# One kernel on eight cores: the last attention pair's maxima share a double bank, and the steps between attention and the experts change order

## The chip, the cores and the metric

The kernel runs on all 8 cores of one Trainium2 chip. Each core takes one of eight sequences (512 tokens by 128 channels) and talks to no other core. The time is that of the slowest core, in device microseconds (us); the median of 3 runs is 170.63 us (169.6 to 170.91). Engine names: PE is TensorE (its weight loads are shown as PEld), DVE is VectorE, ACT is ScalarE, POOL is GpSimd, and SP is the engine that issues the DMAs.

## The reference

```python
x = data                                    # (8, 512, 128), float32
x = x + attn(layernorm(x))                  # 16 heads of 64
x = x + moe(layernorm(x))

def attn(x):
    q, k, v = split(x @ W_qkv + b_qkv)      # 3 x 1024 columns, 16 heads
    p = softmax(q @ k.T / 8)                # per head, 512 x 512
    return (p @ v) @ W_out + b_out

def moe(x):                                 # 8 experts of width 256, top 2 of them, and one shared
    logits = x @ gate_w.T
    idx = top_k(logits + beta, 2)
    c = scatter(sigmoid(logits[idx]))       # weights by expert, not normalised
    h = silu(x @ gate_proj[e]) * (x @ up_proj[e])
    return sum_e c[:, e] * (h @ down_proj[e]) + shared(x)
```

## The kernel before

All of a core's work is one hand-written program: each engine has a list of instructions in a fixed order, and semaphores alone tie the lists together. Nothing plans or reorders it. A wait holds everything behind it on its own engine.

Float32 values go through PE as two parts, a rounded one ("high") and the remainder ("low"). `split3` (L185) makes each product of three matmuls: high by high, high by low, low by high. Mostly ACT writes the high part out of PSUM, and DVE or POOL subtracts it for the low one.

**Attention** goes through eight pairs of heads (u = 0 to 7). For a pair, PE projects queries and keys (`pe_qk`), multiplies the high parts alone for the row maxima (`pe_max`, four pieces j = 0 to 3, each filling a double bank of PSUM), DVE reduces each piece (`dve_max`, L750), PE transposes the maxima (`pe_mt`), DVE writes them as a row (`dve_mr`, L761), and SP sends the row by DMA into the operand of the scores (`put_m`, L874). SP has sent queries and keys before that (`put`, L866 to L870, four DMAs for each head). PE makes the scores in four pieces (`pe_scores`, L420 and L421), ACT takes each piece's exponential twice (L697 in float32, L698 in float16), POOL or DVE subtracts (`p_low`, L711), and PE multiplies with the values (`pe_pv`, L432 to L434). DVE normalises (`dve_norm`, L769 and L772), PE transposes (`pe_ot`, L451), and `pe_y` projects to the output. The pairs overlap: while pair u's scores are made, the maxima of pair u + 1 and the values of pair u - 1 are worked on.

PSUM holds two double banks for the scores and two others, `ox_pair` (halves `o_bank` and `x_bank`) and `qk_pair` (halves `qv_bank` and `k_bank`). `max_pair` says which one takes which piece of the maxima; before, they alternate. `o_bank` also takes the products with the values, `x_bank` the projections. `pe_unit_first`, `pe_unit`, `pe_unit_last` and `pe_tail` are PE's order for pair 0, pairs 1 to 5, pair 6, and pair 7; `dve_unit_first`, `dve_unit_last` and so on are DVE's.

**Between attention and the experts** `pe_tail` adds the residual by tokens (`pe_tail_x2`, L621), DVE takes mean and variance of it (L202, L207), normalises (L220), PE transposes (`ln_transpose`, L226), ACT and DVE write high and low parts of the result `xT` (L231, L235, L239), half by half of the 512 tokens. Meanwhile PE makes the last projection into `x_bank`, for which POOL writes the high part (L1091, semaphore `s_osp` at 1) and the low part (L1093, `s_osp` at 2). `keep_warm` (L341) is a number of transposes whose result nobody reads.

**The experts** are n = 0 (shared) and 1 to 8. PE makes `up_gate` and `up_value` for the halves k = 0, 1 of the width (L186 to L188), ACT the silu (L1269), DVE scales it by the routing weight (`scaled`, L1163, for n > 0) and multiplies with the values (`product`, L1169), ACT copies the high part (`h_high`, L966), POOL subtracts (`h_low`, L972), and PE projects down into `y_bank` one expert later (`down_half`, L944 to L946). `bcast` (L895) is a matmul that spreads an expert's routing weights over the partitions. The router itself: PE makes the logits of the two halves (`logits`), ACT a tanh (L1262), DVE a chain of small operations that each wait for the one before (L1135 to L1156), PE transposes the weights (L935), DVE copies them (L1178). `late_low` (L273 on DVE) subtracts the low parts of the weights of experts 6 to 8, half a weight after each of the first six routed experts.

## Time and profile before

| | |
|---|---|
| median of 3 runs | 170.63 us (169.6 to 170.91) |
| the profiled execution | 171.12 us |
| its span on the slowest core (core 1) | 169.3 us |
| spans of the eight cores | 167.3, 169.3, 169.3, 167.0, 167.3, 167.4, 167.3, 167.5 us |
| mean granted clock | 0.997 to 1.000 |
| PE busy | 159.6 us (94%), 1414 instructions |
| DVE busy | 119.5 us (71%), 207 |
| ACT busy | 118.7 us (70%), 167 |
| POOL busy | 117.0 us (69%), 83 |

The span runs from the first to the last instruction of a core. The busy time of an engine is the time in which it executes; idle time of an engine that does not set the pace costs nothing. Matmuls are pipelined, so a PE that is busy all the time may still issue at less than its best pace: the distance between two starts tells that, not the duration of one. All times below are on core 1, from the start of its span.

### The profile page before, as it was taken

To read this page: it belongs to the slowest core of one execution; us is meant where nothing else is said; L and a number is where in the kernel's file an instruction comes from. 1 tells how busy PE (TensorE), PEld (TensorE's weight loads), DVE (VectorE), ACT (ScalarE), POOL (GpSimd) and SP (SyncE) were. 2 spreads that over 40 slices of the span, in tenths; PEclk is the share of its full clock that TensorE was granted. 3 is DMA by queue.
4 is the path that set the end of the run, shared out by engine and by line. 5 is a ranking of instruction groups with operands and counts; after the bars stand their busy time and mean duration, and the time that the engine had idled before them with its cause. 6 is when DMAs were issued, how large, how long until landed. Compare 5 with 4: busy or idle time off the path is not lost.

```text
span 169.3 us, 3694 instructions; the slowest of 8 cores (167.0 to 169.3 us)
## 1 busy us (share of the span) xinstructions
PE 159.6 (94%) x1414; PEld 121.7 (72%) x1414; DVE 119.5 (71%) x207; ACT 118.7 (70%) x167; POOL 117.0 (69%) x83
## 2 busy tenths in 40 slices
PE   6798999899999999999999899999897999999993
PEld 6575677678668578668667488977685877777762
DVE  6527776668768766976877936555846999899674
ACT  3447797799988998989979976982635556465570
POOL 5109995996898999997997559793404456666662
PEclk9999999999999999999999999999999999999999
DMA  6890396493495595793893996200000000000001
GB/s 73 244 306 1 73 217 180 90 214 72 119 227 127 140 208 128 183 206 81 207 217 71 226 220 183 100 0 6 0 0 2 0 0 4 0 0 0 0 0 62
DMA packets 7489, 17.72 MB, mean 105 GB/s; under 512 B 1272, under 2 KB 2096, under 8 KB 7472
## 3 DMA queue, kind: packets, MB, share of 16 engines
q1 hardware_dynamic: 7472, 17.49, 43.0%
q8 instruction: 11, 0.18, 0.4%
q14 instruction: 6, 0.05, 0.1%
HBM read 6.18 MB, written 0.26 MB: 38 GB/s over the span
## 4 chain that ended last, share of the span: by engine, by line
PE 72%; DVE 9%; ACT 5%; SPq 4%; DMA 4%; issue 3%; POOL 2%; DVEq 0%; ACTq 0%
PE scores L420 8%; PE scores L421 6%; PE scores L186 5%; PE scores L188 5%; PE scores L187 5%; PE ox_bank L186 4%; PE ox_bank L432 3%; PE ox_bank L944 3%; PE ox_bank L376 3%; PE ox_bank L433 3%; PE ox_bank L434 3%; PE ox_bank L187 2%; PE ox_bank L188 2%; DMA xn<-x 2%; PE ox_bank L945 2%
## 5 line engine op out<-in xcount | busy, mean ns | idle before, releaser
L711 POOL TENSOR_TENSOR prob<-e,prob 128x1024 f16<-128x1024 f32 x29 | 62.1, 2145 | 13.4 <-ACT prob L698 13.0
L697 ACT ACTIVATE e<-scores 128x1024 f32<-128x1024 f32 x31 | 31.8, 1025 | 8.4 <-PE scores L421 4.5
L972 POOL TENSOR_TENSOR qk<-prob,qk 128x512 fp32r<-128x512 f32 x16 | 20.7, 1294 | 22.5 <-ACT qk L966 22.5
L698 ACT ACTIVATE prob<-scores 128x1024 f16<-128x1024 f32 x31 | 31.8, 1025 | 0.0
L420 PE MATMUL scores<-qk 128*128 128x512 f32 (+1 forms) x64 | 25.4, 405 | 0.2 <-DMA qk<-m_row 0.2
L421 PE MATMUL scores<-qk 65*128 65x512 f32 (+1 forms) x64 | 23.1, 369 | 0.0
L432 PE MATMUL ox_bank<-v_hl,prob 128*128 128x65 f16 x224 | 22.8, 193 | 0.2 <-DVE mx L750 0.2
L433 PE MATMUL ox_bank<-v_hl,prob 128*128 128x64 f16 x224 | 22.7, 195 | 0.0
L434 PE MATMUL ox_bank<-v_hl,prob 128*128 128x65 f16 x224 | 22.6, 192 | 0.0
L432 PEld LDWEIGHTS ox_bank<-v_hl,prob 128*128 128x128 f16 x224 | 20.5, 96 | 2.6 <-DVE mx L750 1.5
L750 DVE TENSOR_REDUCE mx<-ox_bank 128x2 f32<-128x1024 f32 x14 | 17.2, 1225 | 5.5 <-PE ox_bank L376 5.0
L433 PEld LDWEIGHTS ox_bank<-v_hl,prob 128*128 128x128 f16 x224 | 20.7, 97 | 0.1
L434 PEld LDWEIGHTS ox_bank<-v_hl,prob 128*128 128x128 f16 x224 | 20.8, 99 | 0.0
L1269 ACT ACTIVATE e<-scores 128x512 f32<-128x512 f32 x18 | 10.8, 598 | 12.6 <-PE scores L188 12.6
L750 DVE TENSOR_REDUCE mx<-qk_bank 128x2 f32<-128x1024 f32 x14 | 17.1, 1220 | 2.6 <-PE qk_bank L376 2.6
L420 PEld LDWEIGHTS scores<-qk 128*128 128x128 f32 x64 | 12.1, 189 | 6.6 <-issue 5.4
L186 PE MATMUL scores<-xT,w_exp 128*128 128x512 f32 x36 | 14.5, 402 | 0.8 <-DVE prob L1169 0.8
L188 PE MATMUL scores<-xT,w_exp 128*128 128x512 f32 x36 | 14.1, 391 | 0.0
L187 PE MATMUL scores<-xT,w_exp 128*128 128x512 f32 x36 | 14.1, 391 | 0.0
L1163 DVE TENSOR_TENSOR e<-qk_bank,e 128x512 f32<-128x512 f32 x16 | 11.0, 686 | 3.9 <-ACT e L1269 3.0
L421 PEld LDWEIGHTS scores<-qk 65*128 65x128 f32 x64 | 12.2, 190 | 1.2
L1169 DVE TENSOR_TENSOR prob<-scores,e 128x512 f32<-128x512 f32 x17 | 11.7, 691 | 1.4
(220 smaller groups left out, 386.0 us busy)
## 6 DMA issues: line engine op xcount, KB each, us to landing
qk<-nat SPq DMA_DIRECT2D x14, 384.0 KB, 4.0
qk<-nat SPq DMA_DIRECT2D x42, 128.0 KB, 3.9
raw<-experts SPq DMA_DIRECT2D x9, 384.0 KB, 3.6
raw<-wv SPq DMA_DIRECT2D x1, 512.0 KB, 6.2
raw<-wqk SPq DMA_DIRECT2D x1, 512.0 KB, 7.8
raw<-wo SPq DMA_DIRECT2D x1, 512.0 KB, 8.6
xn<-x SPq DMA_DIRECT2D x2, 128.0 KB, 3.2
raw<-wqk SPq DMA_DIRECT2D x1, 256.0 KB, 6.7
```

The lines of the kernel that those rows point to most:

```text
L186: pe.matmul(out_ap, sta_hi, mov_hi, start=start, stop=False)
L187: pe.matmul(out_ap, sta_hi, mov_lo, start=False, stop=False)
L188: return pe.matmul(out_ap, sta_lo, mov_hi, start=False, stop=stop)
L420: pe.matmul(dst, k1[:, u % 2, h, ts], q1[:, u % 2, h, qs], start=True, stop=False)
L421: last = pe.matmul(dst, k2[0:R, u % 2, h, ts], q2[0:R, u % 2, h, qs], start=False, stop=True)
L432: pe.matmul(dst, hi, v[:, 0:HD + 1], start=(t == 0), stop=False)
L433: pe.matmul(dst[:, 0:HD], hi, v[:, HD + 1:], start=False, stop=False)
L434: last = pe.matmul(dst, lo, v[:, 0:HD + 1], start=False, stop=(t == KT - 1))
L697: act.activation(e32[:, i % 2, :], s_bank[i % 2][:, :], ACT.Exp, scale=SCALE)
L698: act.activation(prob_at(u, i, 0), by_tile(u, s_bank[i % 2][:, :]), ACT.Exp, scale=SCALE).then_inc(s_exp, 1)
L711: eng.tensor_tensor(prob_at(u, i, 1), by_tile(u, e32[:, i % 2, :]), prob_at(u, i, 0), ALU.subtract).then_inc(lows, 1)
L750: dve.reduce_max(out, max_pair(u, j)[:, :].rearrange("p (b k) -> p b k", b=2), AX.X).then_inc(s_mx, 1)
```

## The change

There are four groups of edits.

In pair 0, ACT and DVE take the values' third chunk (`act_vh`, `dve_vl`) between the query's part and the key's part of pair 2, and DVE normalises pair 0's first head before the key's low part.

In pair 6's stretch (`pe_unit_last`), pieces 1, 2 and 3 of pair 7's maxima all go to `qk_pair` and piece 0 alone to `ox_pair`. PE makes the first scores before piece 1, the values of pair 5 before piece 2 instead of after piece 3, puts the maxima's transpose into the middle of pair 6's values, and makes the first kept projection (`pe_y(pe, KEPT)`) before pair 7's first scores. DVE normalises pair 5 between pieces 1 and 2.

Before the experts, PE starts the last projection on the high part alone and finishes it with the low part between the transposes; 13 warm-up transposes become 10. ACT copies the first half of `xT` ahead of its table load, and DVE the second half; they had it the other way round. The shared expert gets an order of its own (`up_first`): half of the first gate, the second half's logits, the other half of the gate.

In the router and the experts, DVE makes the shared expert's first product in the middle of the router's chain; PE transposes the routing weights after the second gate of expert 1 and not before it, and broadcasts after expert 1's matmuls and not among them; POOL waits for the end of the router's chain before its first subtraction; from the second routed expert on, ACT copies the high part of the expert before (`h_high(act, n - 1, 1)`) ahead of the silu.

```diff
@@ -171,3 +171,3 @@
         s_gs, s_lg, s_rt, s_sg, s_cz = sems("gate_split logits route_step route_exp c_zeros")
-        s_ct, s_cx = sems("c_transposed c_by_expert")
+        s_rw, s_ct, s_cx = sems("router_weights c_transposed c_by_expert")
         s_oc, s_osp = sems("o_by_channels o_split")
@@ -233,7 +233,7 @@
         def xT_high_vector(dve):
-            dve.wait_ge(s_tr, 3)
-            dve.tensor_copy(xT_hi[:, HALF[0]], xT_bank[2][:, 0:H]).then_inc(s_xv, 1)
+            dve.wait_ge(s_tr, 4)
+            dve.tensor_copy(xT_hi[:, HALF[1]], xT_bank[3][:, 0:H]).then_inc(s_xv, 1)
 
         def xT_low(dve, g):
-            dve.wait_ge(s_xv, 1) if g == 2 else dve.wait_ge(s_xh, min(g, 2) + 1)
+            dve.wait_ge(s_xv, 1) if g == 3 else dve.wait_ge(s_xh, g + 1)
             dve.tensor_tensor(xT_lo[:, HALF[g % 2]], xT_bank[g][:, 0:H],
@@ -309,3 +309,3 @@
                 return (s_bank[0], s_bank[1], qk_pair, qk_pair)[j]
-            return (ox_pair, qk_pair)[j % 2]
+            return ox_pair if j == 0 or (j == 2 and u < LAST) else qk_pair
 
@@ -563,20 +563,21 @@
             pe_max_early(pe, u, v)
-            pe_max_second(pe, v)
             pe_scores(pe, u, 1)
+            pe_max_second(pe, v)
             pe.wait_ge(s_mx, 4 * v + 1)
-            pe_max(pe, v, 2)
+            pe_pv_first(pe, u - 1, 1)
+            pe_pv(pe, u - 1, 1, range(KT)).then_inc(s_pv, 1)
             pe.wait_ge(s_mx, 4 * v + 2)
-            pe_max(pe, v, 3)
+            pe_max(pe, v, 2)
             pe_scores(pe, u, 2)
             pe.wait_ge(s_mx, 4 * v + 3)
-            pe_pv_first(pe, u - 1, 1)
-            pe_pv(pe, u - 1, 1, range(KT)).then_inc(s_pv, 1)
-            pe_mt(pe, v)
+            pe_max(pe, v, 3)
             pe_scores(pe, u, 3)
-            pe_ot(pe, u - 1)
             pe_pv_first(pe, u, 0)
-            pe_pv(pe, u, 0, range(KT)).then_inc(s_pv, 1)
-            pe_scores(pe, v, 0)
+            pe_pv(pe, u, 0, range(HT))
+            pe_mt(pe, v)
+            pe_pv(pe, u, 0, range(HT, KT)).then_inc(s_pv, 1)
+            pe_ot(pe, u - 1)
             pe.wait_ge(s_wo, 2)
             pe_y(pe, KEPT)
+            pe_scores(pe, v, 0)
 
@@ -650,9 +651,11 @@
             pe_tail_x2(pe, 1)
-            keep_warm(pe, quarter[2], 5)
-            pe.wait_ge(s_osp, 2)
-            split3(pe, x_bank[:, :], wo[:, LAST, 0], wo[:, LAST, 1], oT[:, 0], oT[:, 1], stop=False)
+            pe.wait_ge(s_osp, 1)
+            pe.matmul(x_bank[:, :], wo[:, LAST, 0], oT[:, 0], start=True, stop=False)
+            pe.matmul(x_bank[:, :], wo[:, LAST, 1], oT[:, 0], start=False, stop=False)
+            keep_warm(pe, quarter[2], 7)
             ln_transpose(pe, 2)
-            keep_warm(pe, quarter[2], 2)
+            pe.wait_ge(s_osp, 2)
+            pe.matmul(x_bank[:, :], wo[:, LAST, 0], oT[:, 1], start=False, stop=False)
             ln_transpose(pe, 3)
-            keep_warm(pe, quarter[2], 6)
+            keep_warm(pe, quarter[2], 3)
 
@@ -684,4 +687,2 @@
 
-        router_steps = []
-
         def by_tile(u, t):
@@ -802,6 +803,6 @@
             dve.wait_ge(s_kl, 2)
-            for s in range(2):
-                dve_lo(dve, 2, s)
+            dve_lo(dve, 2, 0)
             dve_vl(dve, 2)
             dve_norm_head(dve, 0, 0)
+            dve_lo(dve, 2, 1)
 
@@ -825,6 +826,8 @@
             u, v = LAST - 1, LAST
-            for j in range(4):
+            for j in range(2):
                 dve_max(dve, v, j)
-            dve_mr(dve, v)
             dve_norm_head(dve, u - 1, 1)
+            for j in range(2, 4):
+                dve_max(dve, v, j)
+            dve_mr(dve, v)
             dve_norm_head(dve, u, 0)
@@ -853,5 +856,5 @@
                 ln_norm(dve, 2 + j)
+            xT_low(dve, 2)
             xT_high_vector(dve)
-            for j in range(2):
-                xT_low(dve, 2 + j)
+            xT_low(dve, 3)
 
@@ -924,10 +927,5 @@
                 up_gate(pe, n, k).then_inc(m_g, 1)
-                if k == 0 and n == 0:
-                    logits(pe, 1).then_inc(s_lg, 1)
                 if k == 1 and n == 1:
-                    bcast(pe, 1)
-                up_value(pe, n, k).then_inc(m_u, 1)
-                if k == 0 and n == 1:
 
-                    pe.wait_ge(s_rt, router_steps[0])
+                    pe.wait_ge(s_rw, 1)
                     pe.wait_ge(s_cz, 1)
@@ -937,2 +935,14 @@
                     last.then_inc(s_ct, 1)
+                up_value(pe, n, k).then_inc(m_u, 1)
+
+        def up_first(pe):
+
+            wait_split(pe, 0)
+            up_gate(pe, 0, 0, HALF[0])
+            pe.wait_ge(s_xl, 4)
+            logits(pe, 1).then_inc(s_lg, 1)
+            up_gate(pe, 0, 0, HALF[1]).then_inc(m_g, 1)
+            up_value(pe, 0, 0).then_inc(m_u, 1)
+            up_gate(pe, 0, 1).then_inc(m_g, 1)
+            up_value(pe, 0, 1).then_inc(m_u, 1)
 
@@ -1093,2 +1103,3 @@
                 pool.tensor_tensor(oT[:, 1], o_chan, oT[:, 0].bitcast(F32), ALU.subtract).then_inc(s_osp, 1)
+                pool.wait_ge(s_rw, 1)
                 for n in range(NEXP - 1):
@@ -1132,2 +1143,14 @@
 
+                def scaled(n, k):
+                    dve.wait_ge(m_silu, MT * n + k + 1)
+                    dve.wait_ge(m_cb, n)
+                    wait(dve, m_h, MT * (n - 1) + k + 1 if n > 1 else 0)
+                    dve.tensor_tensor(sc[:, k], c_bank[n % 2], sl[:, k], ALU.mult).then_inc(m_sc, 1)
+
+                def product(n, k):
+                    dve.wait_ge(m_u, MT * n + k + 1)
+                    dve.wait_ge(m_sc, MT * (n - 1) + k + 1) if n > 0 else dve.wait_ge(m_silu, k + 1)
+                    wait_h_low(dve, n - 2, k)
+                    dve.tensor_tensor(hf[:, n % 2, k], u_bank[k], (sc if n > 0 else sl)[:, k], ALU.mult).then_inc(m_h, 1)
+
                 dve.wait_ge(s_gs, 3)
@@ -1139,2 +1162,3 @@
                 dve.wait_ge(s_rt, n)
+                product(0, 0)
                 for t in range(KT):
@@ -1155,16 +1179,3 @@
                 dve.wait_ge(s_rt, n)
-                n = step(dve.tensor_tensor(c_hl[:, :, 1, :], cw, c_hl[:, :, 0, :].bitcast(F32), ALU.subtract))
-                router_steps.append(n)
-
-                def scaled(n, k):
-                    dve.wait_ge(m_silu, MT * n + k + 1)
-                    dve.wait_ge(m_cb, n)
-                    wait(dve, m_h, MT * (n - 1) + k + 1 if n > 1 else 0)
-                    dve.tensor_tensor(sc[:, k], c_bank[n % 2], sl[:, k], ALU.mult).then_inc(m_sc, 1)
-
-                def product(n, k):
-                    dve.wait_ge(m_u, MT * n + k + 1)
-                    dve.wait_ge(m_sc, MT * (n - 1) + k + 1) if n > 0 else dve.wait_ge(m_silu, k + 1)
-                    wait_h_low(dve, n - 2, k)
-                    dve.tensor_tensor(hf[:, n % 2, k], u_bank[k], (sc if n > 0 else sl)[:, k], ALU.mult).then_inc(m_h, 1)
+                dve.tensor_tensor(c_hl[:, :, 1, :], cw, c_hl[:, :, 0, :].bitcast(F32), ALU.subtract).then_inc(s_rw, 1)
 
@@ -1174,4 +1185,3 @@
 
-                for k in range(MT):
-                    product(0, k)
+                product(0, 1)
                 dve.wait_ge(s_ct, 1)
@@ -1229,5 +1239,5 @@
                 act_exp(act, 0, 3)
-                for s in range(2):
-                    act_hi(act, 2, s)
+                act_hi(act, 2, 0)
                 act_vh(act, 2)
+                act_hi(act, 2, 1)
                 act_exp(act, 1, 0)
@@ -1258,4 +1268,4 @@
                     ln_rstd(act, 2 + j)
+                xT_high(act, 2)
                 act.preload_act_table_set("silu_and_others")
-                xT_high(act, 3)
                 act.wait_ge(s_lg, 1)
@@ -1274,4 +1284,7 @@
                 for n in range(1, NEXP):
+                    if n > 1:
+                        h_high(act, n - 1, 1)
                     silu(n, 0)
-                    h_high(act, n - 1, 1)
+                    if n == 1:
+                        h_high(act, n - 1, 1)
                     silu(n, 1)
@@ -1304,6 +1317,5 @@
                 logits(pe, 0)
-                pe.wait_ge(s_xl, 4)
-                up(pe, 0)
-
+                up_first(pe)
                 up(pe, 1)
+                bcast(pe, 1)
                 down(pe, 0)
```

## Rows read from the trace of the kernel before

**Rows 1.** Busy time by stretch: stretch and length, us busy and count per engine, clock, DMA
```profile
33.00:92.90 59.90, 59.59 (x685) 43.16 (x685) 44.02 (x65) 53.38 (x66) 53.46 (x29) 1.00 0.68 158
...
133.33:160.17 26.84, 26.84 (x116) 20.93 (x114) 24.03 (x32) 15.48 (x27) 16.31 (x13) 1.00 0.00 1
```

**Rows 2.** PE's timeline, pair 1: start, length, engine, line, operation [idle before, releaser]
```profile
33.06 0.50 PE L376 MATMUL ox_bank<-nat 64*128 64x512 f32 x2 [0.68 <-DVE o_sb L772]
```

**Rows 3.** PE's timeline, pairs 6 and 7
```profile
91.83 0.47 PE L420 MATMUL scores<-qk 128*128 128x512 f32 x1
...
93.71 0.50 PE L376 MATMUL qk_bank<-nat 64*128 64x512 f32 x2 [0.28 <-DVE nat L735]
...
97.45 0.21 PE L432 MATMUL ox_bank<-v_hl,prob 128*128 128x65 f16 x1
...
98.94 0.27 PE L386 MATMUL qk_bank<-ident,mx 128*8 128x128 f32 x1
...
102.42 0.36 PE L420 MATMUL scores<-qk 128*128 128x256 f32 x1 [0.16 <-DMA qk<-m_row]
```

**Rows 4.** PE's timeline, last projection to first broadcast
```profile
118.95 0.71 PE L341 MATMUL scores<-ident 128*128 128x128 f32 x5
...
120.42 0.49 PE L186 MATMUL ox_bank<-oT,wo_s 128*128 128x512 f32 x1 [0.76 <-POOL oT L1093]
...
122.66 0.24 PE L186 MATMUL qk_bank<-gsp,xT 128*128 128x8 f32 x1
...
128.46 0.50 PE L186 MATMUL scores<-xT,w_exp 128*128 128x512 f32 x1 [0.76 <-DVE prob L1169]
...
129.26 0.60 PE L935 MATMUL ox_bank<-ident,wv_s 128*128 128x128 f32 x4
...
130.73 0.47 PE L895 MATMUL qk_bank<-nat 128*128 128x512 f32 x1 [0.17 <-DVE nat L1178]
```

**Rows 5.** PE's timeline, one round of the expert loop
```profile
155.68 0.39 PE L186 MATMUL scores<-xT,w_exp 128*128 128x512 f32 x1
...
158.41 0.39 PE L944 MATMUL ox_bank<-qk,w_exp 128*128 128x512 f32 x1
...
159.12 0.50 PE L944 MATMUL ox_bank<-qk,w_exp 128*128 128x512 f32 x1
```

**Rows 6.** DVE's timeline, pair 0's first normalisation
```profile
30.25 1.41 DVE L735 SCALAR_TENSOR_TENSOR nat<-qk_bank,first_s,nat 128x512 fp32r<-128x512 f32 x2 [1.57 <-ACT nat L667]
31.58 0.68 DVE L742 TENSOR_TENSOR v_hl<-ox_bank,v_hl 128x512 f16<-128x512 f32 x1
...
32.39 0.43 DVE L772 TENSOR_TENSOR o_sb<-ox_bank,rec 128x256 f32<-128x256 f32 x1
...
33.67 1.23 DVE L750 TENSOR_REDUCE mx<-ox_bank 128x2 f32<-128x1024 f32 x1 [0.86 <-PE ox_bank L376]
```

**Rows 7.** ACT's timeline, pair 2's high parts
```profile
29.43 1.27 ACT L667 ACTIVATE nat<-qk_bank,first_s 128x512 fp32r<-128x512 f32 x2
```

**Rows 8.** DVE's timeline, pair 7's row of maxima
```profile
99.25 0.28 DVE L761 TENSOR_SCALAR m_row<-qk_bank 8x128 fp32r<-8x128 f32 x1 [1.04 <-PE qk_bank L386]
```

**Rows 9.** SP's timeline, the rows of pairs 6 and 7
```profile
90.00 1.32 SPq L874 DMA_DIRECT2D qk<-m_row  x2
...
99.88 1.32 SPq L874 DMA_DIRECT2D qk<-m_row  x2
```

**Rows 10.** DVE's timeline, last product of an expert
```profile
154.90 0.69 DVE L1169 TENSOR_TENSOR prob<-scores,e 128x512 f32<-128x512 f32 x1
```

**Rows 11.** ACT's timeline, that product's copy
```profile
157.06 0.62 ACT L966 ACTIVATE qk<-prob 128x512 fp32r<-128x512 f32 x1
```

**Rows 12.** Line 273 on DVE: ns min/median/max, first and last start, forms
```profile
L273 DVE TENSOR_TENSOR w_exp<-raw,w_exp x6: 1137/1160/1618, 134.1 to 155.5; 128x384 fp32r<-128x384 f32 x6
```

**Rows 13.** PE's timeline, start of the kernel
```profile
6.22 0.73 PE L226 MATMUL ox_bank<-ident,xn 128*128 128x128 f32 x2 [1.22 <-DVE xn L220]
...
7.59 1.92 PE L341 MATMUL qk_bank<-ident 128*128 128x128 f32 x8
```

12 lines of the change are left out of this document (6 added, 6 removed).

## The prediction

> **What bounds the kernel now.** I read the spans of the cores first, then the page's busy shares, then the busy time by stretch, then the timeline of each engine around every edit. TensorE (PE) is the bound almost everywhere: from 33.0 to 92.9 us it is busy for 59.59 of 59.90 us, and through six experts for all of 26.84 us [rows 1]. So an edit pays only where PE stands still, or where a matmul slot is wider than it need be. Four such places lie next to the edits. At 33.06 us PE has waited 0.68 us for VectorE's (DVE's) normalisation of the first pair [rows 2]. Between 92.9 and 104.2 us it waits in small pieces for DVE and for a DMA [rows 3]. Between 119 and 131 us it stands 0.76 us before the last projection and 0.76 us before the second expert's value matmuls, then 0.17 us before the broadcast [rows 4]. In the expert loop the second half of each down projection starts late, without being listed as idle [rows 5]. The clock is granted in full (1.00, the 2.4 GHz level) in both stretches of [rows 1].
>
> **First pair: -0.66 us.** DVE does two low parts of 1.41 us together from 30.25 us, then the values' low part, then the normalisation, which ends at 32.82 us; PE follows at 33.06 [rows 2, 6]. One low part costs a slot of (31.58 - 30.25)/2 = 0.66 us. It moves behind the normalisation. ScalarE (ACT) must deliver the values' high part earlier: its two copies start at 29.43 and take 1.27 us together [rows 7], a slot of 0.57 each, so values moved between them start at 30.0 and end near 30.6, in time for DVE at 30.9. PE could take at most its idle of 0.68 us plus the wide first slot; I take 0.66. The moved low part is then wanted by the fourth descriptor of the first put and by the second maxima 1.6 us later; it ends at 32.8, before both. SP's puts start 0.24 us later because the key's high part ends later; the row they deliver is used ten microseconds on, so that costs nothing. If PE's cover in the middle did not hold, 0 of this would arrive; bounds 0 and -0.7.
>
> **Last pair: -0.1 us.** I lay the new order out in slots. A pair of maxima takes 0.33 us of PE (0.43 after a wait), scores 1.05 to 1.14, pair 5's values 1.49 (97.45 to 98.94 [rows 3]); a reduction starts 0.57 to 0.61 us after its maxima (33.06 to 33.67), lasts 1.23 and frees its bank 0.04 later [rows 2, 6]. From 92.92 us: maxima 0 to 93.25, scores to 94.39, maxima 1 to 94.72, wait 0.12 for reduction 0, values of pair 5 to 96.33, maxima 2, scores to 97.80. Reduction 2 stands behind pair 5's normalisation in DVE's queue and starts at 97.07, so maxima 3, which now want the same double bank, start at 98.34: a new wait of 0.54. Scores, then half of pair 6's values, bring the maxima's transpose to 100.57; the row is written at 101.06, where before the transpose at 98.94 gave 99.25 plus 0.28 [rows 3, 8]. Under the row's DMA now lie the other half (0.75), the transposes (0.49) and the first projection (0.70), up to 102.52. For the DMA the two bounds are close: issued at 90.00 behind a quiet queue, its scores start at 91.83 at the latest, so under 1.83 us; issued at 99.88, directly behind the last put, 2.54 us [rows 3, 9]. The new issue at 101.09 comes 1.25 us after the last put has been issued, so I take the near one and 0.03 more: scores at 102.95, their half of 1.03 us done at 103.98 and, with 0.1 for wide first slots, the second half at 104.08 against 104.15. With the far price it is 104.8, +0.6. Three waits go (0.28 and 0.16 as listed and one for a reduction, near 1.1 with their wide slots) and three come (0.12, 0.54, 0.43). The exponentials of pair 6 come a microsecond earlier, because the values of pair 5 release their buffer at 96.5 and not at 99.1; PE stays the bound after them, so that is worth nothing. Bounds -0.6 and +0.8.
>
> **Before the experts: -1.7 us.** Before, PE needs 14.38 us from 118.95 to 133.33 (start of the third expert; the chain of waits has it there). Afterwards: the first two matmuls of the last projection start at 119.15 on the high half, seven warm-up transposes end at 120.4, transposes of the normalised tiles follow as DVE delivers them (second at 120.6, fourth at 121.31), the third projection matmul between them. The wait of 0.76 us and three of thirteen warm-ups go. DVE then has the low part of the first half at 121.77; PE starts the logits at 121.92 against 122.66 [rows 4]: -0.74. The split first gate costs 0.47 + 0.43 for 0.77: +0.13. From here PE has five gate and value groups of 0.70 in a row. The router's chain is 1.04 us earlier at its start, but the first product now stands in it, and that waits for the value matmuls, so it ends at 127.63, only 0.17 earlier than before. PE reaches the transposes of the weights at 128.32, 0.7 later than that: no wait, and the stall at 128.46 is gone [rows 4], since the product that released it now ends near 125.8, ahead of the chain's rest. The broadcast follows the transposes by 1.47 us as before (129.26 to 130.73); 1.12 of it is filled with transposes and one value group, 0.3 us remains idle. Broadcast at 129.74, down projection 1.36, second broadcast: third expert at 131.65 against 133.33, -1.68. GpSimd (POOL), held until the router's weights are done, starts its low parts at 127.7 and ends the second at 130.35; PE wants it at 130.75. Bounds: if the 0.7 us of slack is used up and the broadcast comes 0.8 later, -0.9; if the 0.3 us vanishes too, -2.0.
>
> **Expert loop: -0.5 us.** Six experts take 26.84 us, 4.47 each [rows 1]; the twelve gate and value matmuls from 155.68 to 158.41 are 0.2275 us apart [rows 5], and 19 at that pace make 4.32. The 0.14 us lies where the second half of each down projection waits for POOL: product done at 154.90 + 0.69 = 155.59, but ACT copies it only at 157.06, behind a silu that waits for PE; POOL's part follows, and PE starts at 159.12 [rows 5, 10, 11]. Copy first gives the low part 1.4 us earlier and frees 6 x 0.14 = 0.84 us. Against that, DVE is only 1.0 us earlier than before while PE is 1.7, so in the first rounds the low part arrives 0.1 to 0.2 us late. The new circle on ACT and DVE (product, copy 0.62, silu 0.60, two scalings, two products) comes to 4.2 us, under 4.32. I take -0.5, between 0 and -0.8.
> A row shows what could eat this: DVE's weight subtraction takes 1137 ns at best and 1618 at worst [rows 12], and the long ones are those that POOL's subtraction ran into from the start. The Trainium skill, "GPSIMD Engine Reference", section Specifications, says that POOL shares its SBUF interfaces with DVE, with contention when a DVE instruction has two SBUF inputs. With POOL's part moved to just behind the product it overlaps every one of them; by that rule DVE's round is 4.46 us and the loop gains nothing, the sum -2.4. The trace agrees with the rule for two of six and not for the four that POOL also overlapped in part.
>
> **Sum.** -0.66 - 0.07 - 1.68 - 0.5 = -2.9 us. The profiled execution took 171.12 us (span 169.3 and 1.8 around it) and would take 168.2; the median of the runs shown is 170.63, 0.5 below it, which gives **167.7 us**.
>
> **Rivals.** (a) The last pair is dearer and the loop gives nothing: DMA at 2.54 us and DVE's round at 4.46. For it: both prices stand in rows. Against: the queue is emptier at the new issue. -0.66 + 0.6 - 1.68 - 0.1 = -1.8, 168.8 us. Chance 0.20.
> (b) Only half of the router's gain arrives: silu and product are later than laid out, PE stands before the weights' transposes, and the first pair's 0.66 us is lost in the middle, where PE and DVE hand the maxima to and fro at zero slack. -0.1 - 0.9 - 0.2 = -1.2, 169.4 us. Against: both engines shift together there. Chance 0.12.
> (c) Slower: the one-bank chain of the last pair starves PE until its pace falls. On this core PE stood 1.22 us before 6.22 us and afterwards made eight 128-column transposes in 1.92 us, 0.24 each, against five in 0.71 at 118.95 [rows 4, 13]; the granted clock is recorded as 1.00 there too, so the pace is read off the spacing alone. It stayed slow for about 4 us, which is 2 us lost. It decides if the waits at maxima 3 and at the row's DMA grow to the length of that one: 1.5 us of longer waits and two such stretches, +5.5 - 2.9 = +2.6, 173.2 us. Against: my waits there are 0.54 and 0.43. Chance 0.05.
> (d) The whole of each bound: loop 0.8, router 2.0, last pair 0.6 gained: -4.1, 166.5 us. Chance 0.08.
>
> **Numbers.** My forecast has 0.55, with a range of its own from 166.9 to 168.6. The range from 166.5 to 169.5 holds the forecast, (a) and (b), and leaves out (c) and the edge of (d). One per cent (1.7 us, about what a measurement of this kernel can tell from no change) puts the border at 168.9: faster 0.79 (forecast, (d), most of (a)), within 0.16, slower 0.05.
>
> **What would show it.** First pair: PE's second maxima near 32.4 us on this core, no wait for the normalisation. Last pair: PE waits for the reduction before the fourth maxima (about 0.5 us) and 0.4 us for the row's DMA; over 1 us at either speaks for (a) or (c). Router: logits within 3 us of the last residual matmul, no wait for the first product, 0.3 us before the first broadcast. Loop: rounds of 4.33 to 4.4 us, POOL's second low part ended a microsecond before PE wants it; 4.47 and subtractions of 1.6 us speak for (a). I am wrong if PE's idle time shrinks and the span doesn't, since I count on PE being the bound from 33 us to the end.

## The result: 168.0 us, 2.3 us less, and the profile after

The changed kernel takes 168.0 us in the median of 4 runs (167.85 to 168.18), against 170.3 us of 4 runs before. The ratio is 0.987, with a 95% interval from 0.982 to 0.991. The profiled execution took 167.85 us. Of all executions used below one was slow (181.29 us, with a granted clock of 0.82 to 0.86 on four cores), and it is left out. Two lines of the page, the span and the busy time, share of the span and instructions of each engine:

```profile
span 166.1 us, 3694 instructions; the slowest of 8 cores (163.9 to 166.1 us)
...
PE 158.4 (95%) x1414; PEld 121.9 (73%) x1414; DVE 119.4 (72%) x207; ACT 119.3 (72%) x167; POOL 117.7 (71%) x83
```

The slowest core carries 1 to 2 us more than the others from its start, so spans of different kernels are hard to compare at 0.5 us. I count from PE's first score matmul of pair 1 (L420; 31.19 us on the core that [rows 2] is from) and take the median over the eight cores. The slowest core then adds up: 31.19 + 138.1 = 169.3 us before, 30.80 + 135.1 = 165.9 after, against spans of 169.3 and 166.1. Of the 3.2 us between the two spans, 0.4 are that core's earlier start.

| us from the first score of pair 1 | second maxima | pair 7's scores, 1st and 2nd half | residual | logits | broadcast 1 | 2 | 3 | 8 | end |
|---|---|---|---|---|---|---|---|---|---|
| before | 1.87 | 71.13, 72.87 | 86.39 | 91.39 | 99.48 | 101.87 | 106.32 | 128.73 | 138.09 |
| after | 1.21 | 71.25, 72.30 | 85.68 | 89.96 | 97.67 | 99.35 | 104.20 | 125.75 | 135.12 |

The end is the end of the span, which is given to 0.1 us, so ends compare to about 0.05 us; the eight cores of one execution lie 0.15 to 0.5 us apart there, and up to 0.8 in two runs.

The 2.97 us fall into -0.66 up to the second maxima, -0.05 from there to the residual (84.52 to 84.47), -1.81 from the residual to the second broadcast (15.48 to 13.67), -0.45 from there to the end. Inside the last term, the first routed round is longer by 0.40 (4.45 to 4.85), the five after it together shorter by 0.86 (22.41 to 21.55), and the rest is equal (9.36, 9.37).

The timelines of the kernel after are from core 4, where the first score stands at 28.99 us. PE's timeline (start, length, engine, line, operation, idle before and releaser), at the places of [rows 2 to 5]:

```profile
30.20 0.50 PE L376 MATMUL ox_bank<-nat 64*128 64x512 f32 x2
...
93.70 0.50 PE L376 MATMUL qk_bank<-nat 64*128 64x512 f32 x2
...
95.63 0.50 PE L376 MATMUL qk_bank<-nat 64*128 64x512 f32 x2 [0.31 <-DVE mx L751]
...
97.87 0.27 PE L386 MATMUL qk_bank<-ident,mx 128*8 128x128 f32 x1
...
100.33 0.36 PE L420 MATMUL scores<-qk 128*128 128x256 f32 x1 [0.29 <-DMA qk<-m_row]
...
119.03 0.24 PE L186 MATMUL qk_bank<-gsp,xT 128*128 128x8 f32 x1
...
125.26 0.60 PE L933 MATMUL ox_bank<-ident,wv_s 128*128 128x128 f32 x4
...
126.73 0.47 PE L898 MATMUL qk_bank<-nat 128*128 128x512 f32 x1 [0.18 <-DVE nat L1188]
...
128.40 0.39 PE L898 MATMUL qk_bank<-nat 128*128 128x512 f32 x1
...
132.47 0.50 PE L954 MATMUL ox_bank<-qk,w_exp 128*128 128x512 f32 x1 [0.28 <-POOL qk L982]
133.27 0.40 PE L898 MATMUL qk_bank<-nat 128*128 128x512 f32 x1
...
137.59 0.39 PE L898 MATMUL qk_bank<-nat 128*128 128x512 f32 x1
```

The wait of 0.68 us of [rows 2] is gone. The one-bank chain waits 0.31 us for a reduction and 0.29 us for the row's DMA. The stall of 0.76 us of [rows 4] is gone and 0.18 us of idle stands before the first broadcast (0.17 before). The first routed round (128.40 to 133.27) waits for POOL; the next (133.27 to 137.59) takes 4.32 us without a wait.

DVE's timeline: the row of maxima ([rows 8]), the first product inside the router's chain, two steps of the chain, the second of them its last, the second product, and three late low parts ([rows 12]):

```profile
98.17 0.28 DVE L762 TENSOR_SCALAR m_row<-qk_bank 8x128 fp32r<-8x128 f32 x1 [0.74 <-PE qk_bank L386]
...
122.11 0.69 DVE L1154 TENSOR_TENSOR prob<-scores,e 128x512 f32<-128x512 f32 x1 [0.32 <-PE scores L188]
...
124.09 0.19 DVE L1175 TENSOR_TENSOR route<-route 128x32 f32<-128x32 f32 x1
...
124.53 0.19 DVE L1180 TENSOR_TENSOR wv_s<-route,wv_s 128x32 fp32r<-128x32 f32 x1
124.64 0.68 DVE L1154 TENSOR_TENSOR prob<-scores,e 128x512 f32<-128x512 f32 x1
...
130.11 1.15 DVE L273 TENSOR_TENSOR w_exp<-raw,w_exp 128x384 fp32r<-128x384 f32 x1
...
134.15 1.17 DVE L273 TENSOR_TENSOR w_exp<-raw,w_exp 128x384 fp32r<-128x384 f32 x1
...
146.40 1.59 DVE L273 TENSOR_TENSOR w_exp<-raw,w_exp 128x384 fp32r<-128x384 f32 x1
```

POOL's timeline: the subtractions of the shared expert behind the hold, then those of three routed experts:

```profile
124.81 2.55 POOL L982 TENSOR_TENSOR qk<-prob,qk 128x512 fp32r<-128x512 f32 x2 [7.34 <-DVE wv_s L1180]
129.54 2.87 POOL L982 TENSOR_TENSOR qk<-prob,qk 128x512 fp32r<-128x512 f32 x2 [2.18 <-ACT qk L976]
133.59 2.88 POOL L982 TENSOR_TENSOR qk<-prob,qk 128x512 fp32r<-128x512 f32 x2 [1.18 <-ACT qk L976]
...
146.29 2.87 POOL L982 TENSOR_TENSOR qk<-prob,qk 128x512 fp32r<-128x512 f32 x2 [1.76 <-ACT qk L976]
```

### The profile page after: what moved, and what is told of

It is laid out like the page before. It is cut to its first block, busy times and chain, and to the rows that moved or that the text cites. A ratio compares the mean times of both kernels' runs of the same rounds, so it can differ in the third digit from the quotient of the medians.

```text
span 166.1 us, 3694 instructions; the slowest of 8 cores (163.9 to 166.1 us)
## 1 busy us (share of the span) xinstructions
PE 158.4 (95%) x1414; PEld 121.9 (73%) x1414; DVE 119.4 (72%) x207; ACT 119.3 (72%) x167; POOL 117.7 (71%) x83
## 4 chain that ended last, share of the span: by engine, by line
PE 79%; DVE 8%; ACT 4%; DMA 3%; issue 2%; POOL 2%; SPq 0%; DVEq 0%; ACTq 0%
PE scores L420 9%; PE scores L421 7%; PE scores L188 5%; PE scores L186 5%; PE scores L187 5%; PE ox_bank L432 4%; PE ox_bank L433 4%; PE ox_bank L434 4%; PE ox_bank L186 3%; PE ox_bank L376 3%; PE qk_bank L376 3%; PE ox_bank L188 2%; PE ox_bank L187 2%; DMA xn<-x 2%; DVE mx L751 2%
## 5 line engine op out<-in xcount | busy, mean ns | idle before, releaser
L982 POOL TENSOR_TENSOR qk<-prob,qk 128x512 fp32r<-128x512 f32 x16 | 22.0, 1380 | 17.7 <-ACT qk L976 9.9
L420 PE MATMUL scores<-qk 128*128 128x512 f32 (+1 forms) x64 | 25.4, 405 | 0.3 <-DMA qk<-m_row 0.3
L751 DVE TENSOR_REDUCE mx<-qk_bank 128x2 f32<-128x1024 f32 x15 | 18.3, 1222 | 3.5 <-PE qk_bank L376 3.5
L751 DVE TENSOR_REDUCE mx<-ox_bank 128x2 f32<-128x1024 f32 x13 | 15.9, 1225 | 4.8 <-PE ox_bank L376 4.4
L420 PEld LDWEIGHTS scores<-qk 128*128 128x128 f32 x64 | 12.1, 189 | 7.2 <-issue 5.9
L976 ACT ACTIVATE qk<-prob 128x512 fp32r<-128x512 f32 x16 | 10.1, 631 | 8.8 <-DVE prob L1154 8.8
L186 PE MATMUL scores<-xT,w_exp 128*128 128x512 f32 (+1 forms) x37 | 14.5, 391 | 0.0
L187 PE MATMUL scores<-xT,w_exp 128*128 128x512 f32 (+1 forms) x37 | 14.2, 383 | 0.0
L188 PE MATMUL scores<-xT,w_exp 128*128 128x512 f32 (+1 forms) x37 | 14.2, 383 | 0.0
L1148 DVE TENSOR_TENSOR e<-qk_bank,e 128x512 f32<-128x512 f32 x16 | 11.0, 686 | 3.1 <-ACT e L1279 2.1
```

The lines of the kernel that those rows point to most:

```text
L186: pe.matmul(out_ap, sta_hi, mov_hi, start=start, stop=False)
L187: pe.matmul(out_ap, sta_hi, mov_lo, start=False, stop=False)
L188: return pe.matmul(out_ap, sta_lo, mov_hi, start=False, stop=stop)
L420: pe.matmul(dst, k1[:, u % 2, h, ts], q1[:, u % 2, h, qs], start=True, stop=False)
L751: dve.reduce_max(out, max_pair(u, j)[:, :].rearrange("p (b k) -> p b k", b=2), AX.X).then_inc(s_mx, 1)
```

## The experiments

**The four parts, each alone.** Three are edits on the kernel before: the first pair (edit 1), the last pair (2) and ScalarE's order in the loop (4). The part before the experts (3) is the kernel after with the other three parts put back. The code is shortened.

```diff
# 1: pair 0 alone
-for s in range(2): dve_lo(dve, 2, s)
-dve_vl(dve, 2); dve_norm_head(dve, 0, 0)
+dve_lo(dve, 2, 0); dve_vl(dve, 2); dve_norm_head(dve, 0, 0); dve_lo(dve, 2, 1)
-for s in range(2): act_hi(act, 2, s)
-act_vh(act, 2)
+act_hi(act, 2, 0); act_vh(act, 2); act_hi(act, 2, 1)
# 2: pe_unit_last, dve_unit_last and max_pair alone, as in the diff of the change
# 3: the kernel after, with 1, 2 and 4 put back
# 4: the loop's order on ACT alone
+if n > 1: h_high(act, n - 1, 1)
 silu(n, 0)
-h_high(act, n - 1, 1)
+if n == 1: h_high(act, n - 1, 1)
 silu(n, 1)
```

> The kernel before, with the edit in pair 0 alone. Theory (each part acts where PE stood still, and the gain is carried to the end): PE's wait of 0.68 us for the normalisation goes, every core's span is 0.65 us shorter, median core span near 166.7 us against 167.3. Rival (the 0.65 us is swallowed between pairs 1 and 5, where PE and DVE hand the maxima to and fro, or comes back in front of the scores of pair 7, whose row waits for SP's puts): span within 0.2 us of before, and the lost time shows as a longer wait of PE between 33 and 103 us.

> The kernel before, with the edits around pair 7's maxima alone (banks, PE's and DVE's order in pair 6). Theory (old waits are traded for new ones of the same size): median core span within 0.2 us of before (167.3 us), with PE waits of 0.3 us in front of the fourth maxima and 0.3 us for the row of maxima. Rival (the edit is worth something, since the exponentials of pair 6 start a microsecond earlier and the first projection covers the row's DMA): span at least 0.5 us shorter.

> The kernel before, with the edits between attention and the experts and in the router, without those of pair 0, of the last pair, and without ACT's copy ahead of the silu. Theory: this part carries the most, the second broadcast comes 1.9 us earlier than before and the median core span is 1.8 us shorter, near 165.5 us. Rival (the router's part is only worth something together with ACT's new order, because DVE comes only 1.0 us earlier and the first down projections wait for POOL): the broadcast is 1.9 us earlier but the span at most 1.2 us shorter.

> The kernel before, with ACT's copy ahead of the silu alone. Theory (the 0.14 us lost in each round is POOL's subtraction starting late, and nothing else): rounds of 4.31 us instead of 4.47, median core span 0.8 us shorter, near 166.5 us. Rival (DVE's subtraction of weights, run into by POOL's, sets the round): rounds of 4.4 us or more, and at most 0.3 us shorter.

| us from the first score of pair 1 | second maxima | pair 7's scores | residual | logits | broadcast 1 | 2 | 3 | 8 | end | against before |
|---|---|---|---|---|---|---|---|---|---|---|
| 1, first pair | 1.20 | 70.49, 72.22 | 85.75 | 90.75 | 98.85 | 101.21 | 105.68 | 128.05 | 137.47 | -0.62 |
| 2, last pair | 1.87 | 71.91, 72.94 | 86.33 | 91.32 | 99.41 | 101.80 | 106.26 | 128.65 | 138.06 | -0.03 |
| 3, before the experts | 1.86 | 71.27, 73.00 | 86.53 | 90.81 | 98.52 | 100.21 | 105.05 | 127.43 | 136.84 | -1.25 |
| 4, loop | 1.87 | 71.10, 72.84 | 86.36 | 91.35 | 99.44 | 101.81 | 106.11 | 127.64 | 137.20 | -0.89 |

The ratios of the timed runs to the kernel before were 0.999 (0.995 to 1.003), 1.000 (0.996 to 1.004), 0.992 (0.989 to 0.996) and 0.997 (0.993 to 1.001): the timed medians alone can't tell 1, 2 and 4 apart, the counted stretches can. The parts add up to -2.79 of -2.97 us, so they are nearly independent. The theories of 1 and 2 hold; edit 2 has its two new waits at 0.29 us each on core 4, for 0.3 expected. Part 1 keeps its gain through the whole middle: 0.64 us at the scores of pair 7, 0.62 at the end. Part 2 brings pair 7's first scores 0.78 us later and the second half 0.07 later; it gets that back in pair 7's tail. Part 3 gains 1.66 us up to the second broadcast, where 1.9 was expected, and then loses 0.41, since its first routed round takes 4.84 us as in the kernel after; the end is 1.25 us earlier for 1.8 expected. So its theory missed, and the number is near the rival's (at most 1.2); but ACT's new order does not win back the first round, which takes 4.85 us in the kernel after too. Part 4 shortens every round and loses nothing, as its theory had it (rounds of 4.31 us; 0.8 expected, 0.89 counted).

**The last pair in its company.** The kernel after with the old order of the last pair:

```diff
-return ox_pair if j == 0 or (j == 2 and u < LAST) else qk_pair
+return (ox_pair, qk_pair)[j % 2]
...
```

> The changed kernel with the old order and old banks around pair 7's maxima. Theory (this edit is worth nothing, traded waits): median core span within 0.2 us of 164.2 us. Rival: at least 0.4 us longer, because the edit pays only together with the others.

The second half of pair 7's scores comes at 72.31 against 72.30, the residual at 85.84 against 85.68, the end at 135.32 against 135.12. So the new order is worth 0.16 to 0.20 us beside the other parts, 0.16 of it between pair 7's scores and the residual and none in the stretch it rearranges. The cores of this run end between 135.0 and 135.8, so a gain this small is not clear of their spread; the theory (within 0.2 us) holds. Ratio to before 0.984 (0.980 to 0.987).

**The first product's place.** The kernel after, with the shared expert's first product out of the router's chain again:

```diff
 dve.wait_ge(s_rt, n)
-product(0, 0)
 for t in range(KT):
...
+product(0, 0)
 product(0, 1)
```

> The changed kernel with the shared expert's first product back behind the router's chain on DVE. Theory (moving the product into the chain is what frees PE's second value group, at the price of a later end of the chain): the chain ends about 0.5 us earlier, but PE waits some 0.9 us in front of the first value group of routed expert 1, and the span grows by 0.6 to 0.9 us. Rival (the earlier logits alone did it): the span stays within 0.2 us.

PE's timeline on core 4 (first score at 29.06) has a wait where the stall of [rows 4] stood:

```profile
124.42 0.50 PE L186 MATMUL scores<-xT,w_exp 128*128 128x512 f32 x1 [0.45 <-DVE prob L1154]
```

The wait is half of the 0.9 us expected, the first broadcast comes at 98.36 instead of 97.67 and the end at 135.84, 0.72 later, as the theory has it. Out of the chain, the product lets the chain end 0.90 us earlier (94.75 instead of 95.65, the median of the cores), which PE has no use for: it reaches the transposes behind the chain only 2.15 us later, against 0.53 in the kernel after.

**The steps between attention and the experts.** The kernel after with the old warm-ups, the last projection in one piece, the old shares of `xT` and the undivided first gate:

```diff
-pe.wait_ge(s_osp, 1)
-pe.matmul(x_bank[:, :], wo[:, LAST, 0], oT[:, 0], start=True, stop=False)
-pe.matmul(x_bank[:, :], wo[:, LAST, 1], oT[:, 0], start=False, stop=False)
-keep_warm(pe, quarter[2], 7)
+keep_warm(pe, quarter[2], 5)
+pe.wait_ge(s_osp, 2)
+split3(pe, x_bank[:, :], wo[:, LAST, 0], wo[:, LAST, 1], oT[:, 0], oT[:, 1], stop=False)
...
-up_first(pe)
+pe.wait_ge(s_xl, 4)
+up(pe, 0)
```

> The kernel after, with the work between the last pair and the experts in its old order: the warm-up matmuls, the first projection and the shares of the transposed rows as before; the new order of the router's chain and of the experts stays. Theory: the logits come about 0.75 us later than in the kernel after (90.7 against 89.96 from the first score of pair 1), and everything behind follows on TensorE, so that the end is at 135.75 to 136.0 instead of 135.12. Rival: the slack of 0.5 us between the end of the router's chain and the transposes of the weights takes most of it, and the end is within 0.2 of 135.12.

Logits at 90.67 (+0.71), first broadcast +0.70, end at 135.88 (+0.76): as the theory has it. Nothing behind takes it up, because all that follows on PE shifts with it. At the second broadcast, to which the 1.81 us are counted, this step and the one before are worth 0.71 us each (100.06 in both, against 99.35).

**The hold on GpSimd.** The kernel after without it:

```diff
 pool.tensor_tensor(oT[:, 1], o_chan, oT[:, 0].bitcast(F32), ALU.subtract).then_inc(s_osp, 1)
-pool.wait_ge(s_rw, 1)
```

> The kernel after, without the hold that keeps GpSimd's first subtraction behind the router's product; the rest is unchanged. Theory: the hold neither costs nor gives time. GpSimd's first subtraction starts about 1 us earlier and lies beside VectorE's chain of the router, which may end up to 0.2 us later; the transposes of the weights follow that chain with 0.5 us to spare (124.53 against 125.26 on the core that was read), so the end, counted from the first score of pair 1, stays at 135.12 within 0.1. Rival: the chain is slowed by more than 0.5 us, as each of its small operations shares with GpSimd, and the end is at 135.4 or later.

The theory falls, and the rival's time comes (135.4 or later). The end is at 135.68, 0.56 later, the first broadcast 0.54 later and the second 0.77 (100.12). At the second broadcast the hold is thus worth as much as each of the two steps above; the three overlap, since 0.71, 0.71 and 0.77 are more than the 1.81 us of the part. Ratio to before 0.984 (0.978 to 0.989). POOL's timeline, then DVE's and PE's, on core 4:

```profile
124.22 1.30 POOL L982 TENSOR_TENSOR qk<-prob,qk 128x512 fp32r<-128x512 f32 x1 [6.46 <-ACT qk L976]
```

```profile
124.16 0.19 DVE L1172 TENSOR_TENSOR route<-both 128x32 f32<-128x32 f32 x1
124.38 1.19 DVE L1174 TENSOR_TENSOR route<-route 128x32 f32<-128x32 f32 x1
...
125.82 0.19 DVE L1179 TENSOR_TENSOR wv_s<-route,wv_s 128x32 fp32r<-128x32 f32 x1
```

```profile
126.07 0.66 PE L933 MATMUL ox_bank<-ident,wv_s 128*128 128x128 f32 x4 [0.36 <-DVE wv_s L1179]
```

A step of 128 x 32 that takes 0.19 us in the kernel after takes 1.19 here (1.18 to 1.20 on all eight cores). It starts 0.16 us after POOL's subtraction and ends 0.05 us after it (124.22 + 1.30 = 125.52, 124.38 + 1.19 = 125.57). The chain isn't slowed a little at each step, as the rival had it; one step with both inputs in SBUF ends only when POOL's instruction is over. The Trainium skill, "SBUF — State Buffer", section "SBUF: two separate sides", calls the port pair of GpSimd and VectorE "an exclusive lock, not a bandwidth split": who starts first has it for the whole instruction, where VectorE's operation has two SBUF inputs and GpSimd's reads SBUF. By that rule the step cannot end before POOL's 1.30 us are over, a delay of at most the 1.14 us that were left at its start; 1.00 was measured, and the trace agrees. The late low parts read the same way: in the kernel before, on core 4, POOL's subtractions and DVE's beside them were

```profile
131.36 1.30 POOL L972 TENSOR_TENSOR qk<-prob,qk 128x512 fp32r<-128x512 f32 x1 [1.86 <-ACT qk L966]
...
139.80 1.29 POOL L972 TENSOR_TENSOR qk<-prob,qk 128x512 fp32r<-128x512 f32 x1 [0.79 <-ACT qk L966]
```

```profile
131.93 1.15 DVE L273 TENSOR_TENSOR w_exp<-raw,w_exp 128x384 fp32r<-128x384 f32 x1
...
139.91 1.59 DVE L273 TENSOR_TENSOR w_exp<-raw,w_exp 128x384 fp32r<-128x384 f32 x1
```

The short and the long one end equally long after POOL: 133.08 - 132.66 = 0.42 us and 141.50 - 141.09 = 0.41. The two lengths of [rows 12] are one own price and two waits, on all eight cores. It also goes the other way: in the kernel after, where POOL's two subtractions stand back to back and a late low part waits for the first, the first takes 1.29 or 1.30 us and the second 1.47 to 1.62.

**Late low parts one round later.** The kernel after, with none after the first routed expert and two after the sixth:

```diff
-if n <= 2 * len(LATE):
+if 2 <= n <= 2 * len(LATE):
+    late_low(n - 2)
+if n == 2 * len(LATE):
     late_low(n - 1)
```

> The changed kernel with DVE's subtractions of expert weights one round later (none in the first routed round, two in the sixth). Theory (POOL's subtractions take 1.44 us instead of 1.30 where DVE's subtraction of weights runs beside them): in the first round POOL's two subtractions take 1.30 us each, PE's wait there shrinks from 0.45 to about 0.2 us, and the span by 0.2 us. Rival (POOL is slow there for another reason, such as ACT's copies or PE's reads): POOL's durations stay at 1.44 us.

POOL's first pair behind the second broadcast takes 2.69 us instead of 2.87 (1.30 for each subtraction), and the third broadcast comes 0.18 us earlier (104.02), so the theory holds for that round. But the two late low parts together hold DVE for 2.73 us in the sixth round; the last product, its copy and a silu come late, and PE's timeline on core 4 has, in the last expert,

```profile
160.41 0.36 PE L954 MATMUL ox_bank<-qk,w_exp 128*128 128x256 f32 x1 [0.97 <-POOL qk L1001]
```

so the end is at 135.76, 0.64 later. DVE has no room for a second one in a round, as long as each waits for POOL, and 0.18 of the first round's excess of 0.54 us (4.85 - 4.31) is POOL's wait for DVE. Ratio to before 0.984 (0.979 to 0.989).

**The broadcast between the matmuls of a group.** The kernel after, with the transposes of the weights inside expert 1's second gate and the first broadcast inside its second value group (shortened):

```diff
+def up_between(pe, dst, at, s, after, between):
+    w = slice(at, at + P)
+    wait(pe, s, 2)
+    pe.matmul(dst[:, :], w_exp[:, 1, 0, w], xT_hi[:, :], start=True, stop=False)
+    if after == 1: between(pe)          # transposes of the weights
+    pe.matmul(dst[:, :], w_exp[:, 1, 0, w], xT_lo[:, :], start=False, stop=False)
+    if after == 2: between(pe)          # bcast(eng, 1)
+    return pe.matmul(dst[:, :], w_exp[:, 1, 1, w], xT_hi[:, :], start=False, stop=True)
```

> The changed kernel, but in the second routed round of PE the transposes of the routing weights stand behind the first matmul of the second gate group instead of behind its third, and the first broadcast stands between the second and third matmul of the following value group instead of behind it. Theory (after the change DVE's chain from those transposes to the first scaling sets the start of the expert loop, and PE pays for it twice: 0.3 us in front of the broadcast and about 0.45 us in front of the first down projection that waits for POOL): the broadcast starts 0.4 us earlier, both waits nearly vanish, median core span 0.6 us shorter than the changed kernel's 164.2 us. Rival (the transposes then wait for the end of the router's chain, and each interruption of a group costs wide slots): span within 0.2 us.

PE's timeline on core 4, whose first score is at 29.46 here and not at 28.99, has no idle before the broadcast, and the down projection that stood 0.28 us idle in the kernel after now has no listed idle, only a slot wider by 0.15 us (0.38 from the start before it, where 0.23 is PE's pace):

```profile
125.26 0.64 PE L939 MATMUL ox_bank<-ident,wv_s 128*128 128x128 f32 x4
...
126.77 0.47 PE L898 MATMUL qk_bank<-nat 128*128 128x512 f32 x1
...
132.50 0.50 PE L971 MATMUL ox_bank<-qk,w_exp 128*128 128x512 f32 x1
```

The end is at 134.71, 0.41 earlier than in the kernel after. The median is 167.31 us (6 runs), the ratio to before 0.980 (0.975 to 0.984). The broadcast is the head of a serial chain (scaled, product, copy, two subtractions) that ends at the first round's wait: 0.43 us earlier there is 0.18 us less up to the second broadcast and 0.24 us less in the round behind it (4.61 instead of 4.85). The theory had asked for 0.6 us in all, with both waits nearly gone; the second is smaller but stays.

**The same without the hold.**

```diff
 # in the kernel of the last experiment
-pool.wait_ge(s_rw, 1)
```

> The kernel with the transposes of the weights and their first broadcast between the first up projections, and in addition without the hold on GpSimd. Theory: the hold costs nothing there either, and the end is that of the kernel with the transposes between the projections, 134.71 from the first score of pair 1, within 0.1. Rival: with GpSimd's subtractions 1 us earlier the rest of the wait ahead of the first down projections goes too, and the end is at 134.5 to 134.6.

Both fall: the end is at 135.73, 1.02 later. The transposes stand 0.08 us behind the chain in the kernel with the hold, against 0.53 in the kernel after, so 0.45 us more of the 1.0 us that one step waits for POOL reaches PE. The median is 168.22 us (5 runs).

**A late low part where POOL stands.** The kernel with the transposes between the projections again, and in the second routed round one late low part behind the first product:

```diff
 product(n, 0)
+if n == 2:
+    late_low(0)
 scaled(n, 1)
...
-if n <= 2 * len(LATE):
+if 2 <= n <= 2 * len(LATE):
     late_low(n - 1)
```

> The kernel with the transposes of the weights between the first up projections, and in addition VectorE's late low parts moved: none after the first routed expert, in the second one behind its first product (where GpSimd stands) and one after its last product, the others where they were. Theory: VectorE's subtraction of 128 x 384 needs 0.42 us by itself and the 1.15 to 1.6 us of the records are its wait for GpSimd's running subtraction, while GpSimd's pair of 2.87 us holds the wait the other way round. So the moved one takes 0.42 us, GpSimd's first pair in the loop 2.6 us, PE loses the rest of its wait ahead of the first round's down projections, and the end is 0.15 to 0.25 us earlier: 134.46 to 134.56 from the first score of pair 1 against 134.71. Rival: the subtraction takes 1.15 us of its own because both inputs lie in SBUF; then it shows 1.15 us also where GpSimd stands, scaled and product behind it are 1.2 us later, and the end is later than 134.71.

DVE's timeline, then POOL's, on core 4:

```profile
132.14 0.55 DVE L273 TENSOR_TENSOR w_exp<-raw,w_exp 128x384 fp32r<-128x384 f32 x1
...
133.99 0.69 DVE L273 TENSOR_TENSOR w_exp<-raw,w_exp 128x384 fp32r<-128x384 f32 x1
```

```profile
128.92 2.69 POOL L999 TENSOR_TENSOR qk<-prob,qk 128x512 fp32r<-128x512 f32 x2 [1.76 <-ACT qk L993]
132.97 1.29 POOL L999 TENSOR_TENSOR qk<-prob,qk 128x512 fp32r<-128x512 f32 x1 [1.36 <-ACT qk L993]
134.82 1.30 POOL L999 TENSOR_TENSOR qk<-prob,qk 128x512 fp32r<-128x512 f32 x1 [0.55 <-ACT qk L993]
```

The price is near the theory's: with POOL standing since 131.61, the subtraction takes 0.55 us (0.42 expected, 1.15 by the rival), and the one that starts during POOL's ends 0.42 us after it (134.68 and 134.26). The rival is out. The time does not follow, though: the third broadcast is 0.21 us earlier (103.57), but the next product behind the moved part is 0.44 us later on core 4, POOL's second subtraction ends at 136.12 and PE's down projection waits for it, and the end is at 134.79, within 0.1 us of the kernel without the move. With 167.26 us (7 runs) and a ratio of 0.980 (0.977 to 0.984) it can't be told from the kernel with the transposes between the projections. Both beat the kernel before by 2% and, by the counted ends, the kernel after by 0.3 to 0.4 us.

**The same in all timed runs.** The counted stretches are from one profiled execution of each kernel, and the medians of the timed runs are too coarse to rank the variants: without the hold the ratio is 0.984 and in the kernel after 0.987, though the count puts the first 0.56 us later. The spans of the single cores leave out the slowest core's start. The median core of each run, and of these the median over the runs of a kernel:

| kernel | core span, us | kernel | core span, us |
|---|---|---|---|
| before | 167.4 | product back | 165.2 |
| 1, first pair | 166.8 | old steps between | 165.1 |
| 2, last pair | 167.3 | no hold | 165.0 |
| 3, before the experts | 166.0 | late low parts shifted | 165.0 |
| 4, loop | 166.4 | between the matmuls | 164.0 |
| after | 164.5 | the same, no hold | 164.9 |
| old last pair | 164.6 | low part where POOL stands | 164.0 |

Up to 0.1 us the order is that of the counted ends. Only the last pair stays open: 0.1 us is less than one kernel's runs differ (164.2 to 164.6 for the kernel after).

## Why the prediction was right, and where a step was not

**First pair: -0.66, forecast -0.66.** The second maxima come at 30.20 - 28.99 = 1.21 us, and alone the edit gives 0.62 at the end. PE and DVE hand the maxima to and fro without slack through seven pairs, and both shift together; rival (b)'s loss in the middle was at most 0.05 us.

**Last pair: -0.05 up to the residual, forecast -0.07; both of its new waits were too dear.** At the fourth maxima 0.31 us was measured for 0.54, at the row's DMA 0.29 for 0.43, and the wait of 0.12 before the values of pair 5 isn't there. The DMA took 1.85 us from SP's issue at 98.48 to the scores at 100.33, for which 1.86 was taken out of [rows 3, 9]; the far price of 2.54, on which rival (a) rested, didn't come. In spite of the shorter waits the first scores are 0.78 us later than before in edit 2, where 0.53 was forecast, so the work between was laid out too tight. One sum is also short by 0.10: a transpose at 100.57 and the 0.31 and 0.28 us of [rows 3, 8] give the row at 101.16 and not at 101.06, and the second half at 104.18, 0.03 later than before where the forecast had it 0.07 earlier. Edit 2 has it 0.07 later. That the stretch came out at -0.05 is therefore errors that cancel, and not this part's gain: it brought 0.03 alone and at most 0.20 in company.

**Before the experts: -1.81, forecast -1.68.** The logits gain 0.72 us behind the residual (5.00 to 4.28; forecast 0.74). The router's chain ends at 124.72 on core 4, 95.73 us from the first score; the forecast of 127.63, counted so and less the 0.73 us forecast for the two parts ahead, is 95.7. The slack before the transposes is 0.54 us for 0.7, the idle before the broadcast 0.18 for 0.3. What the prediction left without a price is the hold. It let POOL start behind the chain and gave that no worth; without it the same chain ends 1.0 us later, and 0.56 us would have been lost.

**Expert loop: -0.45, forecast -0.5, a sum of two terms that were both too small.** Rounds 2 to 6 take 4.31 us, PE's pace, and not 4.33 to 4.4: 0.86 us. The first round takes 4.85: the low part that was to be "0.1 to 0.2 us late" costs 0.54 us over PE's pace. That comes from the router: part 3 alone loses 0.39 us in this round, part 4 alone gains 0.15 there. Between the residual and the second broadcast the new router brings PE 1.81 us forward, but the first broadcast only 1.10 (13.09 to 11.99 us), and the chain that it heads takes as long as in part 4 alone: 5.68 us to the end of POOL's second subtraction in both, the median of the cores (5.99 before, where ACT's copy came late). In part 4 POOL is done 0.33 us before PE wants it; 0.71 us less of a lead makes that a wait.

**The reading of the late low parts was wrong.** The prediction took 1137 ns for their own price and only the two long ones for disturbed ones, so the trace seemed to agree with the rule of the shared interfaces in two cases of six. Own price is 0.55 us; all six waited for POOL, before and after. Hence the rival's round of 4.46 us, with 1.6 us for each, had no ground: in the new order most of them start 0.6 us into POOL's instruction and take 1.15 to 1.21, and their mean went from 1306 ns before to 1241. POOL's mean rose from 1294 to 1380 ns:

```profile
L982 POOL TENSOR_TENSOR qk<-prob,qk 128x512 fp32r<-128x512 f32 x16 | 22.0, 1380 | 17.7 <-ACT qk L976 9.9 <-DVE wv_s L1180 7.3
...
L273 DVE TENSOR_TENSOR w_exp<-raw,w_exp 128x384 fp32r<-128x384 f32 x6 | 7.4, 1241 | 0.0
```

These are groups by line and shape, on core 0 (busy us, mean ns, idle before and releasers). The rise on POOL costs PE 0.2 us, in the first round alone.

**The rivals.** (a) would have shown DVE rounds of 4.46 us and a DMA of 2.5: neither is there. (b) wanted PE standing before the weights' transposes: it does not. (c) wanted longer waits than 1 us and a slower PE: the waits are 0.31 and 0.29, with the clock granted at 1.00 throughout. Its row was also misread: on that core PE made its first 15 transposes, ahead of the stop of 1.22 us, just as slowly (3.46 us, 0.22 from start to start), so the row shows a slow start of the kernel and no fall after a stop. (d) needed 2.0 before the experts, which came near (1.81), 0.8 in the loop, where the five rounds alone gave 0.86 and the first took 0.40 back, and 0.6 at the last pair, which never came.

**The time.** The counted gain is 2.97 us for 2.9 forecast. 167.7 us was taken from it and 168.0 measured. The 0.3 us between stands in none of the steps. What moves from run to run is the start of the slowest core. In PE's timeline at the start of the kernel, the first line below is core 1 of the kernel before, the second core 0 and the third core 4 of the kernel after, whose first scores are at 31.19, 30.80 and 28.99 us:

```profile
1.53 3.46 PE L341 MATMUL qk_bank<-ident 128*128 128x128 f32 x15 [1.53 <-POOL ident L1035]
```

```profile
7.24 1.91 PE L341 MATMUL qk_bank<-ident 128*128 128x128 f32 x8
```

```profile
6.04 1.04 PE L341 MATMUL qk_bank<-ident 128*128 128x128 f32 x8
```

The late cores still make their last transposes 0.21 us apart when the first projection comes, at 8.5 to 9.2 us. That is so on all 14 cores, of 112 in the profiles of all 14 kernels, whose first score is later than 30.6 us; on the other 98 the transposes there are 0.11 to 0.17 us apart, and the projection starts at 7.3 to 8.2. The clock is recorded as 1.00 on both kinds. Each late core had waited 0.58 to 1.22 us for DVE's L220, but so had others (up to 1.01 us) that were not late; what makes PE slow there is not shown.

## What to carry to other kernels

Before pricing an operation of VectorE or GpSimd from a row, look whether the other engine was running: if the row ends a fixed time after the other's instruction, its length is a wait and not a price, and a short operation in a serial chain can take six times its own length (1.19 us for 0.19). A hold on an engine that is off the critical path can then be worth more than a reordering: here 0.56 us for one wait, against 0.2 at most for the last pair's new order. And when one engine is made earlier by a reordering, follow the serial chain that feeds it in the first round after the edit; the steady rounds hide that it did not move with it.

## What was not expected of the hardware

VectorE's 128 x 32 operation with two SBUF inputs took 0.19 us alone and 1.18 to 1.20 us when it began 0.16 us after a 128 x 512 subtraction of GpSimd, on all eight cores. Its 128 x 384 subtraction took 0.55 us alone and 0.69 to 1.65 us behind GpSimd, always ending 0.41 to 0.42 us after it. Operations of VectorE with one input in PSUM (L1148, L1154) kept 0.68 to 0.69 us beside the same subtractions. GpSimd's own second subtraction took 1.47 to 1.62 us instead of 1.30 where VectorE's waited for the first.
